# Rotary sums of both k banks on VectorE, epsilon by a sum over pairs, and stage beginnings made in the stage ahead

**Trace summary.** One profiled execution on the slowest core, in us unless ns is written; L12 is line 12 of the kernel. 1 busy time (PEld: TensorE's weight loads), 2 busy tenths in 40 slices (PEclk: granted clock), 3 DMA queues, 4 the chain that ended last, 5 costly groups with the idle time before them and its releaser, 6 DMA issues. The chain is left out here.

```text
span 3521.8 us, 118898 instructions
## 1 busy us (share of the span) xinstructions
PE 3447.1 (98%) x39075; PEld 3163.7 (90%) x39075; DVE 2825.7 (80%) x6878; ACT 2800.2 (80%) x11157; POOL 2088.2 (59%) x2250
## 2 busy tenths in 40 slices
PE   8999999999999999999989999999999999999989
PEld 8999999999999999989888898989888888888879
DVE  6777777786666666677789999999899999999943
ACT  7888888888888888875567888888788888888878
POOL 4444444444444444445577777777777777777744
PEclk9999999999999999999999999999999999999999
DMA  6000000000000000000000000000000000000001
GB/s 146 0 0 0 0 0 0 0 18 2 0 0 0 0 0 0 0 25 0 0 2 0 0 0 0 0 0 0 17 2 0 0 0 0 0 0 0 1 12 37
DMA packets 33111, 23.16 MB, mean 7 GB/s; under 512 B 13103, under 2 KB 29551, under 8 KB 33007
## 3 DMA queue, kind: packets, MB, share of 16 engines
q1 hardware_dynamic: 32719, 20.76, 2.4%
q10 hardware_dynamic: 288, 1.05, 0.1%
HBM read 17.61 MB, written 4.19 MB: 6 GB/s over the span
## 5 line engine op out<-in xcount | busy, mean ns | idle before, releaser
L639 ACT ACTIVATE probs<-bank,neg_max 128x128 f32<-128x128 f32 (+1 forms) x4096 | 1442.0, 381 | 118.2 <-DVE neg_max L914 110.8
L436 POOL TENSOR_TENSOR probs<-probs,inv_sum 128x1024 f32<-128x1024 f32 (+1 forms) x512 | 944.0, 1844 | 774.0 <-DVE inv_sum L921 774.0
L639 ACT ACTIVATION_READ_ACCUMULATOR probs<-bank,neg_max 128x1 f32 x4096 | 915.1, 223 | 0.0
L914 DVE TENSOR_REDUCE neg_max<-bank 128x4 f32<-128x512 f32 (+1 forms) x1024 | 654.1, 659 | 31.0 <-PE bank L1230 17.1
L955 DVE TENSOR_TENSOR rot_mul<-bank,turns 128x512 f32<-128x512 f32 (+1 forms) x1024 | 644.6, 670 | 4.2 <-PE bank L1187 3.1
L1240 PE MATMUL bank<-ident,probs 128*128 128x128 f32 (+1 forms) x4096 | 587.5, 276 | 8.8 <-POOL probs L436 6.5
L648 ACT ACTIVATE probsT<-bank 120x512 f32<-120x512 f32 (+1 forms) x640 | 373.3, 611 | 277.6 <-PE bank L1240 277.5
L462 POOL TENSOR_TENSOR qT<-rot_mul 128x512 f32<-128x512 f32 x256 | 329.7, 1288 | 406.2 <-DVE rot_mul L955 406.2
L1253 PE MATMUL bank<-probsT,v 128*64 128x128 f32 (+1 forms) x8192 | 505.8, 276 | 4.6 <-ACT probsT L648 4.1
L1263 PEld LDWEIGHTS bank<-w_o,oT 128*128 128x128 f32 x4096 | 487.1, 192 | 20.8 <-DVE oT L936 3.0
L1263 PE MATMUL bank<-w_o,oT 128*128 128x128 f32 x4096 | 499.5, 275 | 1.8 <-DVE oT L936 0.9
(11 more groups left out here) (125 smaller groups left out, 7071.7 us busy)
## 6 DMA issues: line engine op xcount, KB each, us to landing
out<-x_all SPq DMA_DIRECT2D x64, 64.0 KB, 1.5
ctx_all<-in_ctx SPq DMA_DIRECT2D x1, 2880.0 KB, 33.0
w_o<-in_L_xcond_o_w SPq DMA_DIRECT2D x2, 512.0 KB, 12.9
rot_mul<-in_L_xcond_sa_wkv SPq DMA_DIRECT2D x2, 512.0 KB, 4.1
w<-in_L_xcond_ff_w SPq DMA_DIRECT2D x3, 256.0 KB, 4.3
w<-in_L_xcond_ca_wkv SPq DMA_DIRECT2D x2, 384.0 KB, 3.4
rot_mul<-in_L_xcond_q ACTq DMA_DIRECT2D x1, 512.0 KB, 4.5
rot_mul<-in_L_xcond_k ACTq DMA_DIRECT2D x1, 512.0 KB, 5.8
```

The costliest lines, as they stand in the source:

```text
L436: pool.tensor_tensor(pg, pg, r, ALU.mult).then_inc(p_ready, 1)
L639: last = act.activation(probs[:, c_, k, 0:nk], bank[c_][:, k * nk:(k + 1) * nk], ACT.Exp, bias=neg_max[:, par, h:h + 1], accum_out=row_sum ...
L914: dve.tensor_reduce(neg_max[:, par, HC * c_:HC * c_ + HC], bank[c_][:, 0:HC * st["nk"]].rearrange("p (h j) -> p h j", h=HC), AX_X, ALU.max ...
```

**Starting point.**

| | before |
|---|---|
| time, median of 3 | 3524.04 us (3522.68 to 3527.44) |
| profiled execution, own time | 3523.67 us |
| its span | 3521.8 us |
| PE busy | 3447.1 us (98%) |
| VectorE busy | 2825.7 us (80%) |
| ScalarE busy | 2800.2 us (80%) |
| GpSimd busy | 2088.2 us (59%) |
| mean granted clock of TensorE | 0.996 |
| PE idle, 1580 to 1660 us (gated MLP begins) | 5.1 us |
| PE waited for VectorE's hidden product (L1427 for L1125) | 6.6 us in 14 waits |
| PE busy in the first 20 us | 14.3 us |

**Task.**

```python
# block 0: adaptive layer norm from cond, 16 heads of 64
x = attn(ada_ln(x, cond, n1), ada_ln(x, cond, n1), q1, k1, v1, o1) + x      # self
x = attn(ada_ln(x, cond, n2), ctx, q2, k2, v2, o2) + x                      # cross, ctx (64, 120, 96)
x = ff_gated(ada_ln(x, cond, n3), w1, w2) + x                               # a * gelu(gate) @ w2
# block 1: the same three, with rotary q and k
g = adaln(x, cond, ln1, g1, b1);  x = attn_rope(g, g, sa_wq, sa_wkv, sa_wo) + x
g = adaln(x, cond, ln1, g1, b1);  x = attn_rope(g, ln(ctx), ca_wq, ca_wkv, ca_wo) + x
g = adaln(x, cond, ln2, g2, b2);  x = gelu(g @ ff_w1 + ff_b1) @ ff_w2 + ff_b2 + x
```

**Patch.** In the rotary stages the sum of the first k bank (number 2) goes from GpSimd to VectorE, behind that of number 3 at the step's end; GpSimd's order is lower, second normalisation, bias, spread, two sums, first normalisation. The sum of mean and variance with (0, epsilon) becomes a reduction over pairs within one tile of four columns. In the plain stages the copy of bank Q3 goes from ScalarE to VectorE, and PE turns the next input ahead of the output product. The beginnings of both MLPs and of the first rotary stage are made in the last steps of the stage ahead; in the gated MLP the hidden product comes ahead of the layer norm, and its last two down products come after the first rotary projections. At the start of the launch the first bias comes as two rows beside cond, VectorE makes one of the high parts, and the other conditioning products come later.

```diff
@@ statistics
-                    dve.tensor_tensor(dst, mean_var_of[kind][0:rows, :], zero_eps[0:rows, :], ALU.add).then_inc(
-                        stat_ready[kind], 1)
+                    dve.tensor_reduce(dst, mean_var_of[kind][0:src.shape[0], :].rearrange("p (e k) -> p k e", e=2), AX_X,
+                                      ALU.add).then_inc(stat_ready[kind], 1)
@@ GpSimd, steps
                 def plain_step(b, slot):
...
                     norm(*now, 0)
+                    lower(*now)
                     norm(*now, 1)
-                    lower(*now)
                     context_spread(*now)
                 def rotary_step(b, slot):
                     now = (st, b, slot)
                     before = earlier(*now, 1)
                     if before:
+                        lower(*before)
                         norm(*before, 1)
-                        bias(*before)
+                    bias(*now)
                     spread(*now)
                     sums(*now, 0)
                     sums(*now, 1)
                     norm(*now, 0)
-                    sums(*now, 2)
-                    lower(*now)
@@ ScalarE, steps
                 def plain_step(b, slot):
...
+                    attended(*now, 1)
                     exp(*now, 2)
-                    attended(*now, 1)
                     exp(*now, 3)
-                    qk(*now, 3)
                     values(*now, 1)
                 def rotary_step(b, slot):
                     now = (st, b, slot)
+                    before = earlier(*now, 1)
+                    if before:
+                        values(*before, 1)
...
                     exp(*now, 1)
+                    exp(*now, 2)
                     attended(*now, 0)
-                    exp(*now, 2)
                     exp(*now, 3)
                     feed(*now)
-                    values(*now, 1)
@@ VectorE, steps
                 def plain_step(b, slot):
...
+                    keys(*now, 2)
                     center(*now)
-                    keys(*now, 2)
                     attended(*now, 0)
                     inverse(*now, 0)
                     peaks(*now, 3)
+                    keys(*now, 3)
                 def rotary_step(b, slot):
...
                     products(*now, 3)
                     sums(*now, 3)
+                    sums(*now, 2)
@@ VectorE, gated MLP step
-                    if off(st, b, 4):
-                        layer_norm(*off(st, b, 4), slot % 2)
                     half = slot % 2
                     if st["gated"] and off(st, b, 0):
                         gated(b - half, slot - half, half)
+                    if off(st, b, 4):
+                        layer_norm(*off(st, b, 4), slot % 2)
+                    if st["gated"] and isinstance(b, int) and b in (NB - 4, NB - 3):
+                        layer_norm(stages[st["s"] + 1], b - (NB - 4), slot % 2)
@@ PE, beginning of the MLPs, in the stage ahead
+                    if after and c_ == 2:
+                        pe.wait_ge(exp_done, (st["kfirst"] + NB) * CH)
+                        for early in range(2):
+                            turn(after, early, early, MLP_FED_BANK[early])
...
+                    if after:
+                        pe.wait_ge(f_lo_done, 1 if after["gated"] else 2)
+                        up(after, 0, 0, 0)
+                        turn(after, 2, 0, MLP_FED_BANK[2])
@@ PE, beginning of the first rotary stage
+                            if e == 0:
+                                if i % 2 == 0:
+                                    pe.wait_ge(hid_ready, before["kfirst"] + NB - 1 + i // 2)
+                                project_qk(st, e, 0, i, ROT_QK_BANK[i])
+                                if i == 1:
+                                    for b in range(NB - 2, NB):
+                                        down(before, b, b % SLOTS)
+                                    for b in range(2, SLOTS):
+                                        pe.wait_ge(h_ready, st["first"] + b - 1)
+                                        turn(st, b, b % 2, ROT_FED_BANK[b])
@@ PE, plain step
                     values(*now, 1)
+                    feed(*now)
                     finish(*now)
-                    feed(*now)
```

More of the change, by code:

```diff
@@ L258, in parts_at, with mlp_after @@
             return None
+        def mlp_after(st, b, at):
+            return stages[st["s"] + 1] if isinstance(b, int) and b == at and st["s"] in (1, 4) else None
         def ff_parts_at(st, b):
@@ L321, in run_out @@
                     step(b, b % SLOTS)
+                    if early and b == NB:
+                        early(stages[st["s"] + 1])
         block = ctx.enter_context(nc.Block())
@@ L469, in attention @@
                             input_inv_std(b)
-                    for b in range(2):
-                        input_lower(st, b, b)
                     if st["s"] == 0:
+                        for b in range(2):
+                            input_lower(st, b, b)
                         for b in range(2, SLOTS + 1):
@@ L557, in step @@
                         new_inv_std(*off(st, b, -2))
-                for b in range(3):
-                    input_lower(st, b, b)
+                input_lower(st, 2, 2)
                 over(pool, step)
-                for b in range(NB, NB + 2):
-                    step(b, b % SLOTS)
+                if st["gated"]:
+                    for early in range(2):
+                        input_lower(stages[st["s"] + 1], early, early)
+                else:
+                    for b in range(NB, NB + 2):
+                        step(b, b % SLOTS)
             for st in stages:
@@ L699, in exp @@
                         exps(st, b, slot % 2, c_)
+                    after = mlp_after(st, b, NB)
+                    if after and not c_:
+                        for early in range(2):
+                            modulate(after, early, early, MLP_FED_BANK[early])
                 def qk(st, b, slot, i):
@@ L778, in step @@
                         gelu(b - half, slot - half, half)
+                    if isinstance(b, int) and b == 0:
+                        modulate(st, 2, 2, MLP_FED_BANK[2])
                     if off(st, b, 3):
                         modulate(*off(st, b, 3), (slot + 3) % SLOTS, TURN_BANK[1 - slot % 2])
+                    if st["gated"] and isinstance(b, int) and b == NB - 2:
+                        for early in range(2):
+                            modulate(stages[st["s"] + 1], early, early, ROT_FED_BANK[early])
                 act.wait_ge(ld_w[st["s"]], DMA_INC * len(load_order[st["s"]]))
-                for b in range(3):
-                    modulate(st, b, b, TURN_BANK[b % 2])
                 over(act, step)
@@ L996, in attention @@
                             if st["rot"]:
-                                rotate(st, st, e, i, 4 + i)
+                                rotate(st, st, e, i, 4 + i if e else ROT_QK_BANK[i])
+                                if not e and i == 1:
+                                    for b in range(NB - 2, NB):
+                                        add_product(stages[st["s"] - 1], b, 5 + b % 2)
                             elif e and i > 1:
@@ L1000, in attention @@
                         if st["rot"] and not e:
+                            for b in range(NB - 2, NB):
+                                result_statistics(stages[st["s"] - 1], b)
                             layer_norm(st, SLOTS, 0)
@@ L1058, in center @@
                         layer_norm(*ahead, (slot + 1 + st["fore"]) % 2)
+                    for at in range(2):
+                        after = mlp_after(st, b, NB - 1 + at)
+                        if after:
+                            for early in range(2):
+                                layer_norm(after, 2 * at + early, early)
                 def weights(st, b, slot):
@@ L1136, in step @@
                         gated(b - half, slot - half, half)
+                    if off(st, b, 4):
+                        layer_norm(*off(st, b, 4), slot % 2)
+                    if st["gated"] and isinstance(b, int) and b in (NB - 4, NB - 3):
+                        layer_norm(stages[st["s"] + 1], b - (NB - 4), slot % 2)
+                    if st["gated"] and isinstance(b, int) and b == NB - 1:
+                        for early in (2, 3):
+                            layer_norm(stages[st["s"] + 1], early, early % 2)
                     if off(st, b, -2):
@@ L1139, in step @@
                         result_statistics(*off(st, b, -2))
-                for b in range(4):
-                    layer_norm(st, b, b % 2)
                 over(dve, step)
-                for b in range(NB, NB + 2):
-                    step(b, b % SLOTS)
+                if not st["gated"]:
+                    for b in range(NB, NB + 2):
+                        step(b, b % SLOTS)
             for st in stages:
@@ L1171, in other_products @@
                 for k, left in enumerate(w):
```

(93 more changed lines are left out.)

93 lines of the change are left out of this document (55 added, 38 removed).

**Effect.** The kernel now needs 1.7% less time.

| | before | after |
|---|---|---|
| time, median | 3524.99 us (3522.68 to 3527.44) | 3463.68 us (3462.25 to 3464.57) |
| ratio, 95% interval | | 0.9826 (0.9809 to 0.9843) |
| span of the profiled execution | 3521.8 us | 3460.4 us |
| PE busy | 3447.1 us | 3418.0 us |
| VectorE busy | 2825.7 us | 2686.3 us |

The kernel is 61.3 us faster, 1.7%. I forecast 3489 us (35 us less) with 3468 us as the lowest: the direction was right, the size was not. PE's shown idle time fell by 32 us only, from 74.7 to 42.4 us; the other 29 us came out of time in which PE was shown busy.

A forecast was written before the change was run, and what follows sets the result against it. With PE busy 98%, at most about 75 us were open; VectorE set the rotary pace by a little. Gains of 17 + 19 + 3 + 1 = 40 us, less some 5 for new waits, gave 3489 us, range 3468 to 3510.

The forecast's parts named there:

- VectorE sets the pace of the rotary stages by a little, and PE becomes the limit: Rotary stages: VectorE's back-to-back operations set the pace; relieved of about 1 us a step, it leaves PE as limit.
- The step that the prediction read as 12.34 us: Rotary stages: one step read from k sum at 2406.47 to the next at 2418.81, VectorE 6% idle in it.
- The reduction costs 0.2 us, two k sums 0.7 us each: VectorE's rotary step: epsilon reduction about 0.2 us instead of 1.23; two k sums together what one takes now, 1.46.
- The rotary stages give 17 us: Rotary stages: with PE as the limit, 0.13 us less in each of 128 steps, about 17 us.
- The hidden product ahead of the layer norm gives back 3 of the 6.6 us that PE waited for it: Gated MLP: the new order gives back about half of PE's 6.6 us wait for the hidden product, 3 us.
- the bound that the prediction starts from: Whole kernel: PE is busy 98% of the span, so at most about 75 us are open.
- The beginnings give half of idle time and clock, 20 us with the launch: Beginnings of both MLPs and rotary stage: half of PE's idle time and clock loss, about 19 us; launch about 1.
- 5 us off for new waits: Whole kernel: some 5 us of the 40 us gain taken off for new waits.
- The strongest way to the other side: Rotary steps: k sums keep 1.4 us each, VectorE's step grows 0.3 us (38 us), beginnings give half the count; 3545 us.

**Why the prediction had the direction and not the size.**

The main cause of the 61.3 us is that PE, shown busy 98% of the time, waited in many steps for results of VectorE and GpSimd, and for longer than its rows showed: 41.6 us of the gain are in the orders and operations of the steps, and 19.7 us come with the beginnings. In rotary cross-attention and in the last steps of rotary self-attention VectorE's small sum stood behind GpSimd's normalisation, and the k sums of the two engines blocked each other; in the gated MLP the hidden product stood behind the layer norm. Built up from the kernel before (3524.98 us), one part at a time:

| part | measured | forecast |
|---|---|---|
| epsilon as a one-input reduction, alone | -14.0 (3510.96) | 17 for this and the next together |
| first k sum on VectorE, on top of it | -12.7 (3498.24) | |
| hidden product ahead of the layer norm, alone | -14.6 (3510.41) | 3 |
| beginnings, the launch's included: all but them 3483.40, whole change 3463.68 | -19.7 | 19 + 1 |
| new waits and all that was not run by itself | -0.3: the parts add up to -61.0 | +5 |

The last row of the table holds the new orders of GpSimd and ScalarE and those of the plain stages, which were never run alone. In the profiles they are not nothing: with them and the beginnings as before the two rotary stages are 32.0 us shorter than in the kernel before, and 26.8 us with the reduction and the k sum alone, while plain cross-attention is 2.2 us longer.

*VectorE sets the pace of the rotary stages by a little, and PE becomes the limit: right for cross-attention and for the last steps of self-attention, wrong for the steady steps of self-attention.* With the reduction alone, which leaves PE its matmuls, the kernel lost 14.0 us, and the step of cross-attention fell from 12.675 to 12.481 us. In self-attention the same edit took 1.03 us a step off VectorE, the step stayed where it was (12.456 and 12.449 us), and VectorE idled for 1.1 us a step. VectorE's rows stood back to back there and did not set the pace. (The step that the prediction read as 12.34 us is one of two kinds; the other lasts 12.6.) In the changed kernel VectorE waits some 1.2 us a step for PE.

*The reduction costs 0.2 us, two k sums 0.7 us each: right.* They took 0.157 us, and 0.688 us (self) and 0.654 us (cross). The old two-input sum of 128x2 took 1.2 us beside GpSimd in rotary self-attention and 1.87 in cross-attention, each time until GpSimd's normalisation ended. The two k sums had been stretching one another: in cross-attention before, GpSimd's took 1.62 us in the steps in which the scores waited for it; with the reduction alone, VectorE's took 1.68 us in those steps, and the scores started 0.25 us behind it. The Trainium skill says of the pair of SBUF ports that VectorE and GpSimd share, in SBUF — State Buffer, "SBUF: two separate sides", that it is "an exclusive lock, not a bandwidth split" and that an operation of VectorE with two SBUF inputs meets it only against a GpSimd operation that reads SBUF. The traces agree: the 128x2 sum ended 0.09 us behind GpSimd's normalisation in rotary cross-attention, and a reduction of one input took 0.157 us beside the same work. Which operation waits is the one that starts second, by the starts of the rows, for the k sums; in 26 of 52 steps of cross-attention before, though, the row of the 128x2 sum starts 0.08 to 0.10 us ahead of the normalisation's, and the sum waited all the same.

*The rotary stages give 17 us: the failed term, mis-sized.* They gave 26.7 us by those two parts. I spread PE's idle time of one stretch of rotary self-attention, 8.45 of 400 us, over 128 steps of both stages and took half. That stretch was not like the rest: 6.1 of the 8.45 us stood in the stage's last steps, in which VectorE also makes the next stage's weight parts, and in the steady steps ahead of them PE idled 2.2 of 300 us. So the steady steps of self-attention gave little (12.456 to 12.408 us a step), the last steps 6.3 us (from the 57th residual sum to the last, 93.7 to 87.4 us), and cross-attention the most, 23.6 us over the stage (12.675 to 12.318 us a step). There PE was shown idle for 9.8 of 550 us of steady steps, 0.22 us a step, less than what the step fell by.

*The hidden product ahead of the layer norm gives back 3 of the 6.6 us that PE waited for it: the other failed term, the worst in proportion.* It gave 14.6 us when made alone. Two errors met. The wait shown is too short, because a matmul's row is drawn 0.28 us long while the next can start after 0.12: in 48 steps PE lost 11.1 us that this order takes away, by the starts of its rows, and 5.8 were shown. And all of the shown wait went, not half. The Trainium skill, Perfetto Trace Analysis, "Per-instruction lifecycle: what the profiler-reported window actually captures", says that TensorE's end time is estimated and not observed. The trace agrees: rows of 0.28 us start 0.12 us apart. This also makes the bound that the prediction starts from, at most 75 us open because PE is busy 98%, wrong in principle: 29 of the 61 us came out of PE's shown busy time (3447.1 to 3418.0 us).

*The beginnings give half of idle time and clock, 20 us with the launch: near in size,* 19.7 us measured, *and in part by luck.* In the profiled executions 11.6 us of 19.2 lie at the beginnings and ends of stages: 1.3 at the launch, 0.4 at the gated MLP, whose end grew by what its start lost, 6.1 at the rotary stage, 3.8 at the last MLP. The other 7.6 us lie in steps whose order is the same with and without the new beginnings, 2.9 of them in plain self-attention; their cause is open. Over the whole change the time from the gated MLP's last sum to the rotary stage's first fell from 44.9 to 37.1 us, and the granted clock of that stretch rose from 0.81 to 0.91. The eight rotations still stand in a row there: PE waits 7.7 us for the last q and k sums of GpSimd.

*5 us off for new waits: about half of it seen, and made up elsewhere.* Plain cross-attention became 2.4 us longer, the only stage that did.

*The strongest way to the other side, both k sums at 1.4 us each beside GpSimd's normalisation and 3545 us, did not come about.* The two sums took 0.69 and 0.65 us each: GpSimd waits at that point, for the inverse that VectorE makes behind the sums. (Its terms, 38 us more and half of the 19 us back, come to some 3550 us and not to 3545.) A danger like it is real, from another operation of GpSimd: with the first k sum back on GpSimd in the changed kernel VectorE's sum took 1.42 us in cross-attention, and the time was 3473.6 us, 9.95 us more.

One thing was missed on both sides. In the plain self-attention stage the change moves the copy of bank Q3 to VectorE and puts GpSimd's normalisation where the statistics fall. It costs nothing only because of the reduction: with the two-input sum put back in the changed kernel that sum took 1.57 us in most steps there, ScalarE waited 2.6 us a step for the row maxima behind it instead of 1.2, the stage took 30.2 us more and the whole 3502.9 us. A long sum alone does not say so: in the kernel before, the sum for the statistics of the input stood 1.35 us in the mean in the same stage, and with the reduction alone the stage stayed as long as it was (807.5 and 807.7 us). So the reduction is worth 14.0 us in the kernel before and 39.2 us in the kernel after.

**What to carry to other kernels.**

Judge whether PE is the limit by the distance of the starts of its rows, not by their busy share, and by stage, steady steps apart from first and last ones. Rows that stand back to back on another engine make it a suspect and no more: in rotary self-attention VectorE's did, and 1 us a step less on it gave nothing. A row that takes many times what its size asks for (1.2 to 1.9 us for 128x2) is a wait; look at what ends on the neighbouring engine at the same moment, and give VectorE a one-input form of small operations that fall beside GpSimd's long ones. A part's price depends on what else is in the kernel, so undo it in the new kernel as well as making it alone in the old one.

**What was not expected of the hardware.**

- A two-input sum of 128x2 on VectorE takes 0.16 us by itself and 1.0 to 1.97 us beside GpSimd's normalisation of 128x960 or 128x1024 (1.79 and 1.89 us); it ends within 0.1 us of the normalisation, so its length tells only how early in it the sum started.
- The wait goes both ways between the two k sums, to whichever starts second: in cross-attention with the reduction alone, VectorE's, 0.04 us behind GpSimd's, took 1.68 us instead of 0.66; GpSimd's, 0.06 us behind VectorE's, took 1.66 us where one that started first took 1.20.
- Which sum starts first turned with an edit elsewhere: VectorE's was the late one in 13 of 52 steps of cross-attention before and in 39 with the reduction alone, and the one that held the scores changed with it.
- The scores start 0.25 us behind the end of VectorE's k sum where they wait for it, and 0.35 to 0.38 us behind GpSimd's. Scores that start just as a sum ends need not have waited for it: in every second step they did so at their undisturbed distance from the row ahead.
